# x loaded ahead of the first weights, and the first group's keys folded apart from its values

### Which function is being tuned?

```python
h = _layer_norm(x, ln1_scale, ln1_offset)
qh = (h @ wq + bq).reshape(b, q_len, H, K)
kh = (kv_in @ wk + bk).reshape(b, t, H, K)          # kv_in: the context
vh = (kv_in @ wv + bv).reshape(b, t, H, K)
kh = concatenate([kh, bias_k], axis=1); vh = concatenate([vh, bias_v], axis=1)
weights = softmax(einsum('bqhk,bthk->bhqt', qh, kh) / sqrt(K))
x = x + einsum('bhqt,bthk->bqhk', weights, vh).reshape(b, q_len, H * K) @ wo + bo
# a second such layer, h = gelu(layer_norm(x) @ w_fc1 + b_fc1) @ w_fc2 + b_fc2, then a latent attention block
```

### Which lines change?

The load of x goes from behind the first values' weights to directly behind the context; group 0's q, v, o weights come next after its k weights and the constants, and only then group 1's. TensorE runs eleven matmuls on the constant tile, puts x into PSUM, runs four more, projects the keys of group 0 alone, transposes the normalized x, runs two more, transposes the keys into a bank of their own (`LOG`), runs two more, and folds. The values of group 0, the logits of group 0, and then group 1 follow. The other engines take their work in the matching order; GpSimd copies the bias columns behind `root(0)`.

```diff
@@ -79,7 +79,7 @@
 WARM_BANK = (KV, FREE)
 
 
-TURNS = [("kv", 0), ("h", 0), ("kv", 1), ("kv", 2), ("p", 0), ("kv", 3), ("p", 1), ("kv", 4), ("p", 2), ("p", 3), ("kv", 5),
+TURNS = [("h", 0), ("kv", 0), ("kv", 1), ("kv", 2), ("p", 0), ("kv", 3), ("p", 1), ("kv", 4), ("p", 2), ("p", 3), ("kv", 5),
          ("h", 1), ("kv", 6), ("p", 4), ("p", 5), ("p", 7), ("h", 2)]
 FC1_PASSES = [(0, 0), (1, 0), (0, 1)]
 AHEAD, EARLY = 4, 2
@@ -87,7 +87,8 @@
 
 VALUES_BETWEEN = {5: (0, 0), 6: (0, 2), 7: (1, 0)}
 VALUES_AFTER = {5: (0, 1), 7: (1, 1)}
-WARM_UP = 10
+WARM_UP = 11
+WARM_X, WARM_K, WARM_Q = 4, 2, 2
 WARM_NORM, WARM_TURN = (5, 8), 5
 
 
@@ -294,13 +295,11 @@
                                  ).then_inc(sem(f"w{kind}_in{g % SLOTS}"), 16)
 
             sp.dma_start(ctxT[:], a["ctxT"].rearrange("(c p) n -> p c n", p=P)).then_inc(sem("ctx_in"), 16)
+            sp.dma_start(x_sb[:], x_dram).then_inc(sem("x_in"), 16)
             group_loads(0, "k")
             sp.dma_start(consts[:], a["consts"]).then_inc(sem("const_in"), 16)
-            group_loads(0, "v")
-            sp.dma_start(x_sb[:], x_dram).then_inc(sem("x_in"), 16)
-            group_loads(1, "kv")
-            group_loads(0, "qo")
-            group_loads(1, "qo")
+            group_loads(0, "qvo")
+            group_loads(1, KINDS)
 
             sp.wait_ge(sem("rowc_zero"), 1)
             sp.dma_start(rowc[0:1], a["bo"]).then_inc(sem("bo_in"), 16)
@@ -341,9 +340,6 @@
             nc.gpsimd.affine_select(out=ident[:], in_=ident[:], compare_op=ALU.not_equal, fill=1.0, base=0,
                                     pattern=[[-1, P]], channel_multiplier=1).then_inc(sem("ident_done"), 1)
 
-            pool.wait_ge(sem("const_in"), 16)
-            nc.gpsimd.tensor_copy(kT[:, :, T], const("biask")).then_inc(sem("bias_cols"), 1)
-
             def root(n):
 
                 pool.wait_ge(sem("vareps_done"), n + 1)
@@ -386,6 +382,8 @@
 
             pool.wait_ge(sem("pool_const"), 1)
             root(0)
+            pool.wait_ge(sem("const_in"), 16)
+            nc.gpsimd.tensor_copy(kT[:, :, T], const("biask")).then_inc(sem("bias_cols"), 1)
             query_bias(0); query_bias(1)
             pool.wait_ge(sem("bo_in"), 16)
             row_constant(0)
@@ -465,17 +463,18 @@
                     name, each = {"h": ("hT_done", DC), "kv": ("vT_done", 1), "p": ("ptl_done", 1)}[before]
                     pe.wait_ge(sem(name), each * (n + 1))
 
-            def A(g):
+            def A(g, kinds="kv"):
 
                 wait(pe, "kvraw_done", g)
-                for n, kind in enumerate("kv"):
+                for kind in kinds:
+                    n = "kv".index(kind)
                     w_in(pe, g, kind)
                     w = wring(g, kind).rearrange("p (i e c k) -> p i e c k", i=PAIRS, e=2, c=DC)
                     for c in range(DC):
                         for e in range(2):
                             ins = mm(ps[T * e:T * e + T, KV, n * GH * T:(n + 1) * GH * T].rearrange("p (i k) -> p i k", k=K),
                                      ctxT[:, c, :], w[:, :, e, c, :], c == 0, c == DC - 1)
-                ins.then_inc(sem("kv_mm"), 1)
+                ins.then_inc(sem("kv_mm" if kinds[-1] == "v" else "k_first_mm"), 1)
 
             def Tkv(g):
 
@@ -484,6 +483,21 @@
                     turn_bank_free("kv", g)
                 for i in range(2 * PAIRS):
                     ins = pe.transpose(ps[:, kv_bank(g), i * P:(i + 1) * P], kv_raw[:, g % 2, i * P:(i + 1) * P], ident[:])
+                ins.then_inc(sem("kvt_mm"), 1)
+
+            def turn_first_keys():
+
+                pe.wait_ge(sem("k_first_raw"), 1)
+                for i in range(PAIRS):
+                    ins = pe.transpose(ps[:, LOG, i * P:(i + 1) * P], kv_raw[:, 0, i * P:(i + 1) * P], ident[:])
+                ins.then_inc(sem("k_first_turned"), 1)
+
+            def turn_first_values():
+
+                pe.wait_ge(sem("kvraw_done"), 1)
+                turn_bank_free("kv", 0)
+                for i in range(PAIRS, 2 * PAIRS):
+                    ins = pe.transpose(ps[:, kv_bank(0), i * P:(i + 1) * P], kv_raw[:, 0, i * P:(i + 1) * P], ident[:])
                 ins.then_inc(sem("kvt_mm"), 1)
 
             def Bk(g):
@@ -589,12 +603,16 @@
             pe.wait_ge(sem("ctx_in"), 16)
             pe.wait_ge(sem("ident_done"), 1)
             pe.wait_ge(sem("pool_const"), 1)
-            A(0)
             X()
-            Tkv(0); A(1); turn_norm(0)
+            keep_warm(WARM_X, LOG)
+            A(0, "k")
+            turn_norm(0)
+            keep_warm(WARM_K, LOG + 1)
+            turn_first_keys()
+            keep_warm(WARM_Q, LOG + 1)
             pe.wait_ge(sem("const_in"), 16)
             pe.wait_ge(sem("bias_cols"), 1)
-            Bk(0); Tkv(1); C(0); Bk(1); E(0)
+            Bk(0); A(0, "v"); E(0); turn_first_values(); A(1); C(0); Tkv(1); Bk(1)
             for g in range(2, NG + 1):
                 A(g); C(g - 1); Tkv(g); E(g - 1); Ft(g - 2); Bk(g); Gv(g - 2)
             R(0); Ft(3); A(5); Gv(3); Tkv(5); C(4); Bk(5); turn_norm(1)
@@ -907,8 +925,13 @@
 
             act.wait_ge(sem("pool_const"), 1)
             A_(warm_act[:], ones[:, 0:1], ACT.Exp)
+            act.wait_ge(sem("k_first_mm"), 1)
+            A_(kv_raw[:, 0, 0:GH * T], ps[:, KV, 0:GH * T], ACT.Copy).then_inc(sem("k_first_raw"), 1)
             act.wait_ge(sem("const_in"), 16)
-            kv_out(0); kv_out(1); turned_norm(0); bqk_high(0); wk_hi(0); vw_hi(0); bqk_high(1); wk_hi(1); exp(0)
+            turned_norm(0); bqk_high(0); wk_hi(0)
+            act.wait_ge(sem("kv_mm"), 1)
+            A_(kv_raw[:, 0, GH * T:], ps[:, KV, GH * T:], ACT.Copy).then_inc(sem("kvraw_done"), 1)
+            exp(0); kv_out(1); vw_hi(0); bqk_high(1); wk_hi(1)
             for g in range(2, NG):
                 kv_out(g); vw_hi(g - 1); bqk_high(g); pt_hi(g - 2); exp(g - 1); wk_hi(g)
             kv_out(4); vw_hi(3); pt_hi(2); exp(3); wk_hi(4)
@@ -1018,6 +1041,13 @@
                     V.tensor_tensor(dst[:, heads_of(g), 0:T],
                                     ps[:, kv_bank(g), n * GH * T:(n + 1) * GH * T].rearrange("p (h t) -> p h t", t=T),
                                     bias[:, heads_of(g)].unsqueeze(2).broadcast_to([P, GH, T]), ALU.add).then_inc(sem(made), 1)
+
+            def first_turned(n, bank, turned, dst, bias, made):
+
+                dve.wait_ge(sem(turned), 1)
+                V.tensor_tensor(dst[:, heads_of(0), 0:T],
+                                ps[:, bank, n * GH * T:(n + 1) * GH * T].rearrange("p (h t) -> p h t", t=T),
+                                bias[:, heads_of(0)].unsqueeze(2).broadcast_to([P, GH, T]), ALU.add).then_inc(sem(made), 1)
 
             def wk_lo(g):
                 dve.wait_ge(sem("wkh_done"), g + 1)
@@ -1091,13 +1121,16 @@
                     V.tensor_tensor(hT_lo[:, m, :], hT[:, m, :], hT_hi[:, m, :].bitcast(F32), ALU.subtract
                                     ).then_inc(sem("hTl_done"), 1)
 
-            dve.wait_ge(sem("const_in"), 16)
-            V.tensor_tensor(bvd[:], const("bv"), const("biasv"), ALU.subtract).then_inc(sem("bvd_done"), 1)
             dve.wait_ge(sem("x_in"), 16)
             norm_stats(0)
             norm_rows(0)
+            dve.wait_ge(sem("const_in"), 16)
+            V.tensor_tensor(bvd[:], const("bv"), const("biasv"), ALU.subtract).then_inc(sem("bvd_done"), 1)
+            first_turned(0, LOG, "k_first_turned", kT, const("bk"), "kT_done")
+            norm_halves(0); wk_lo(0); maxima(0)
             dve.wait_ge(sem("bvd_done"), 1)
-            kv_turned(0); norm_halves(0); kv_turned(1); wk_lo(0); vw_lo(0); wk_lo(1); maxima(0); less_max(0); sums(0); weights(0)
+            first_turned(1, kv_bank(0), "kvt_mm", vT, bvd[:], "vT_done")
+            less_max(0); kv_turned(1); vw_lo(0); sums(0); weights(0); wk_lo(1)
             for g in range(2, NG):
                 kv_turned(g); vw_lo(g - 1); maxima(g - 1); pt_lo(g - 2); less_max(g - 1); sums(g - 1); weights(g - 1); wk_lo(g)
             kv_turned(4); vw_lo(3); maxima(3); less_max(3); pt_lo(2); sums(3); weights(3); wk_lo(4)
```

### What did one profiled run look like?

One profiled execution on the slowest core, in us unless ns is written; L12 is line 12 of the kernel. 1 busy time (PEld: TensorE's weight loads), 2 busy tenths in 40 slices (PEclk: granted clock), 3 DMA queues, 4 the chain that ended last, 5 costly groups with the idle time before them and its releaser, 6 DMA issues. The chain is left out here.

```text
span 174.2 us, 3062 instructions; the slowest of 8 cores (170.9 to 174.2 us)
## 1 busy us (share of the span) xinstructions
PE 158.4 (91%) x1159; PEld 124.0 (71%) x1161; DVE 106.4 (61%) x209; ACT 80.0 (46%) x146; POOL 82.6 (47%) x97
## 2 busy tenths in 40 slices
PE   6779899999999969999898789889979999988993
PEld 2237688889897747789696289769857566565993
DVE  0032847757691894897988785587786774015741
ACT  3012514333252331272459589736766548344620
POOL 4011493959980599469987691057991000001000
PEclk9999999999999996999999999999999999999999
DMA  6899999999999149999100000000000000000001
GB/s 96 250 319 338 318 347 319 329 317 355 322 314 292 54 120 384 249 231 292 58 0 0 0 0 4 0 0 0 0 4 0 2 4 0 0 0 0 4 0 60
DMA packets 6897, 23.42 MB, mean 134 GB/s; under 512 B 995, under 2 KB 2147, under 8 KB 6244
## 3 DMA queue, kind: packets, MB, share of 16 engines
q1 hardware_dynamic: 6884, 23.24, 43.3%
HBM read 22.98 MB, written 0.26 MB: 133 GB/s over the span
## 5 line engine op out<-in xcount | busy, mean ns | idle before, releaser
L384 POOL TENSOR_TENSOR rowc<-rowc,bvw 128x256 f32<-128x256 f32 x32 | 24.5, 765 | 2.5
L458 PE MATMUL ps<-ring,ctxT 128*64 128x256 f32 x128 | 18.2, 430 | 2.3 <-DMA ring<-in_wgroups 2.3
L350 POOL TENSOR_TENSOR rstd<-vareps,mhalf 128x2 f32<-128x2 f32 x4 | 2.8, 702 | 36.9 <-DVE vareps L1226 25.2
L458 PEld LDWEIGHTS ps<-kT,ring 128*128 128x128 f32 x128 | 14.9, 192 | 1.7 <-issue 1.7
L458 PE MATMUL ps<-kT,ring 128*128 128x65 f32 x128 | 15.3, 273 | 0.9 <-DVE WK_lo L1024 0.7
L458 PEld LDWEIGHTS ps<-ring,ctxT 128*64 128x64 f32 x128 | 9.3, 152 | 9.2 <-issue 3.9
L378 POOL TENSOR_TENSOR bvw<-ring,consts 128x1024 f32<-128x1024 f32 x8 | 15.6, 1949 | 0.4
L358 POOL TENSOR_TENSOR w_lo<-ring,w_hi 128x2048 fp32r<-128x2048 f32 x3 | 14.2, 4740 | 0.8 <-ACT w_hi L905 0.6
L874 ACT ACTIVATE kv_raw<-ps 128x512 f32<-128x512 f32 x8 | 4.8, 595 | 20.1 <-PE ps L458 20.1
L1198 DVE TENSOR_REDUCE mx<-ps 128x2 f32<-128x640 f32 x16 | 12.7, 820 | 0.9 <-PE ps L458 0.6
L980 ACT ACTIVATE plat<-ps 128x512 f32<-128x512 f32 x16 | 8.7, 595 | 7.8 <-PE ps L458 7.7
(11 more groups left out here) (166 smaller groups left out, 433.0 us busy)
## 6 DMA issues: line engine op xcount, KB each, us to landing
ring<-in_wgroups SPq DMA_DIRECT2D x32, 512.0 KB, 14.7
ring<-in_wmlp SPq DMA_DIRECT2D x4, 1024.0 KB, 7.7
l1w<-in_l1w SPq DMA_DIRECT2D x1, 1024.0 KB, 11.0
rows_bc<-in_rows SPq DMA_DIRECT2D x4, 128.0 KB, 10.7
x_sb<-in_x SPq DMA_DIRECT2D x1, 256.0 KB, 8.0
out<-out_sb SPq DMA_DIRECT2D x2, 128.0 KB, 1.8
consts<-in_consts SPq DMA_DIRECT2D x1, 99.0 KB, 6.1
ctxT<-in_ctxT SPq DMA_DIRECT2D x1, 64.0 KB, 2.0
```

The lines of the kernel that those rows point to most:

```text
L350: nc.gpsimd.tensor_tensor(rstd[:], vareps[:], mhalf[:].unsqueeze(1).broadcast_to([P, QT, 1]), ALU.pow).then_inc(sem("rstd_done"), 1)
L384: nc.gpsimd.tensor_tensor(rowc[:, g // NG], rowc[:, g // NG], bvw[:, h], ALU.add).then_inc(sem("rowc_done"), 1)
L458: return pe.matmul(o, w, r, start=start, stop=stop, **k)
```

### What were the times without the change?

| | |
|---|---|
| time, median of 3 runs | 176.39 us (176.0 to 176.62) |
| profiled execution: span of the slowest core (core 2) | 174.2 us; its own device time is not given |
| spans of the 8 cores | 170.9 to 174.2 us |
| TensorE busy | 158.4 us, 91% of the span |
| VectorE, ScalarE, GpSimd busy | 106.4, 80.0, 82.6 us |
| moved by DMA | 23.42 MB |

### What did the forecast say?

TensorE was taken to set the pace after the start. Fold near 12.2 us plus about 11.6 starts group 2 near 23.8 instead of 24.80 us; that 1.0 us, handed on whole, gives 175.4 us, range 174.4 to 176.9.

### What happened to the run time?

The edit saved 1.1% of the run time.

| | before | with the change |
|---|---|---|
| time, median | 176.39 us (176.0 to 176.62, 4 runs) | 174.56 us (173.65 to 174.94, 4 runs) |
| ratio, 95% interval | | 0.9891 (0.9863 to 0.9920) |
| profiled execution: its own time | not given | 174.94 us |
| its span, slowest core | 174.2 us (core 2) | 172.9 us (core 6) |
| spans of the 8 cores | 170.9 to 174.2 us | 170.4 to 172.9 us |

Timed again on another occasion, the changed kernel had 174.86 us (9 runs) beside 176.06 of the kernel before (18 runs), ratio 0.9941 (0.9905 to 0.9977). By these medians the change is worth 1.2 to 1.8 us, by the ratios 1.0 to 1.9. Ratios leave out executions that lie more than 1.5% above the kernel's fastest or in which a whole die was disturbed (four of the ten with the new order alone), and the medians of the experiments do not, so the two can differ by some tenths of a per cent.

The account below looks back on a forecast made before the run.

Parts of the forecast that it names:

- The fold, said to start near 12.2 us: Group 0's query fold, put directly behind the first keys: starts near 12.2 us instead of 16.88, 4.7 earlier.
- group 2 11.6 us behind it: The stretch from group 0's fold to the third group's projection: about 11.6 us instead of 7.92, with more work in it.
- the two waits of about half a microsecond: Behind the fold: logits wait about half a microsecond for the fold's low part, group 1's fold as much for keys.
- From there I expect the shift to be handed on whole: From the start of the third group's projection on: the 1.0 us gained there reaches the end undiminished.
- the forecast 23.8: Start of the third group's projection: near 23.8 us instead of 24.80, 1.0 us earlier.
- The added matmuls as a mere cost: Before the fold: eleven warm-ups at about 0.43 us each from 1.32 us, then four and four more, counted as time only.
- The strongest way to the other side: At the start: keys' weights 2 us later, group 1's keys wait longer; group 2 near 25.8 us, 177.4 us; slower 0.18.

### Why was the prediction right, and what it left out?

The forecast was 175.4 us, 1.0 faster, because the new order brings the first fold (query weights times keys), and with it the start of group 2, forward. Measured were 174.56 (1.8 faster) and, on the second occasion, 174.86 (1.2 faster). The direction and the size came out, but the order alone does not give them; that the number came so near is in part luck.

**The main cause.** With the change TensorE's waits in the first 16 us are shorter or filled, and its clock stays up. With the kernel before, TensorE waited 1.0 to 2.2 us for the first weights and, on seven cores, 0.4 to 2.0 us for the next ones, and on seven of eight cores it ran the values' projection at the lower of its two levels (eight projections in 1.97 us instead of 1.08), on some after a fall of the granted clock to 0.57 in the stretch from 8 to 16 us. With the change, x's addition and the added matmuls stand in those waits; both halves of the first projection take 1.08 to 1.10 us on all eight cores (on one only after x's addition and four added matmuls at the lower level), and group 2 starts 1.2 us earlier on the mean (24.63 to 23.39 us). Adding matmuls alone, with the old order, brought 0.55% (0.23 to 0.86) and moved that start to 23.70 us. The new order alone moved it further, to 23.07 us on the mean of the eight cores, and yet brought nothing (ratio 1.0002, 0.9948 to 1.0055; median of all ten executions 177.15 us beside 176.26): one core in its profiled execution waited 3.05 us for the query weights, lost its clock and ended at 175.2 us while the others ended near 171.0. So the clock is what the gain needs: the order gains only where the clock does not fall. The added matmuls make such a fall rare and do not rule it out: in a variant with them that moved one step of GpSimd, a core's clock fell behind a wait of 1.54 us for the query weights, while cores of the changed kernel waited 1.80 and 1.96 us there and kept it. Whether the whole change is better than the filling alone is not settled: 0.9941 (0.9905 to 0.9977) and 0.9891 (0.9863 to 0.9920) for the one, 0.9945 (0.9914 to 0.9977) for the other, with other executions of the kernel before.

**The time is the slowest of eight cores.** Of the kernel before, 65 of 192 cores in 24 executions on one occasion and 59 of 144 in 18 on another had a mean granted clock below 0.985, with mean spans of 173.6 and 173.4 us; with the change it was 0 of 32 and 1 of 72. (In the profiled execution before, the three cores below 0.985, at 0.979, are ones whose clock fell in the first 16 us; of the other executions only the mean is known.) The slowest core of an execution was one of these in 30 of the 42 executions before, in 1 of 13 with the change, in 1 of 10 with the added matmuls alone and in 9 of 10 with the order alone. Cores whose mean clock was 0.995 or more needed about the same with both kernels, 171.2 to 171.3 us before and 171.3 to 171.5 after. The gain comes from cores that are no longer slow. The two profiled executions by themselves do not show it: their slowest cores start group 2 at 24.80 us before and 24.95 with the change, and differ by a later fall of the clock (110.0 against 108.1 us from the first logits of layer 2 to the end), told of in the last section.

**The fold, said to start near 12.2 us and group 2 11.6 us behind it: the first by luck, the second rightly.** On the eight cores the fold started at 10.76 to 13.34 us, mean 11.8. But the prediction's own terms do not give 12.2: 8.8 us to the end of the first four added matmuls, 1.97 for the keys' half, four more added matmuls at 0.43 and six transposes at the 0.15 that it takes for them further on make 13.4, and then group 2 would have started near 25.0 us, no earlier than before. The measured start is made of other terms. On core 2 the keys' half started at 8.11 us and took 1.08, and transposes and added matmuls took 1.84; three other cores waited 1.1 to 2.0 us for the query weights, which the prediction had not counted. The way from the fold to group 2 was 11.60 to 11.62 us on all eight cores: the values' half, group 1's projection and the two waits of about half a microsecond (0.46 and 0.56 us in the trace) were sized well.

**"From there I expect the shift to be handed on whole": wrong by half a microsecond.** The way from group 2 to the logits of layer 2 grew from 39.35 to 39.87 us on every core. GpSimd, which makes the query bias, came late to it behind the first row constant; ScalarE waited for it with the softmax weights still in PSUM, and TensorE waited for those. With these two steps of ScalarE exchanged, the way was 39.34 to 39.41 us again on five cores; on the other three the clock fell or a projection took longer. The sum ended near the measured time although it held this error, since another one lay against it: group 2 started at 23.39 us on the mean, 0.4 earlier than the forecast 23.8.

**The added matmuls as a mere cost: wrong.** The prediction took them at 0.43 us each, the rate of the beginning, and gave them no effect on the steps around them. Four of them took 1.03 us on core 2, and without them the clock fell behind a wait, as told above. The rows that told of this were there and were read as plain durations: eight projections in 1.97 us at 6.77 us, and sixteen of the same shape in 1.95 us at 24.80. Read as a rate, the first is half the second, so the beginning ran at the lower level. The sum holds both rates side by side: 1.97 us for the keys' half and 1.0 for the values' half, which is as much work.

**The strongest way to the other side did not happen; one core came late by another.** It was to be x's load pushing the keys' weights 2 us back and group 2 to 25.8 us. On the eight cores the keys' projection started at 7.42 to 10.39 us, against 6.70 to 7.95 before, and behind x's addition and the added matmuls TensorE waited for these weights 0.34 us at most in the profiled execution. On core 6 it was x itself that came late, at 6.71 us; the clock rose late too, and group 2 started at 24.95 us.

### What carries over to other kernels?

Compare the duration of the same matmul at the start and in the middle of a kernel before counting instructions: half the rate means that the work ahead of it has not brought the clock up, or that a wait has let it fall. An order that starts useful work earlier can open a new wait for a load, and on several cores the metric takes the one where that wait is longest; a few matmuls on constant data in the wait held the clock here on nearly all cores, for some tenths of a microsecond on those that would not have needed them (171.3 to 171.5 us of span with the change, 171.0 with the order alone, on cores whose clock stayed up). And when work moves forward on one engine, look at the engines whose steps are issued in order: the step they meet first may now be the late one.

### What did the runs show of the hardware that was not expected?

The granted clock in the records does not show the low level of the beginning. Core 2 of the kernel before runs eight projections in 1.97 us at 6.77 and in 1.98 at 10.04 us, and its stretches say full clock:

```profile
0.00:8.00 8.00, 5.68 (x16) 2.20 (x18) 0.17 (x1) 1.49 (x2) 2.10 (x12) 1.00 0.71 158
8.00:16.00 8.00, 6.70 (x34) 3.76 (x32) 2.64 (x10) 0.60 (x1) 1.44 (x3) 1.00 1.03 328
```

The durations decide. The Trainium skill ("TensorE: Matmul & The Clock Gate", Part 1, caveats under "Seeing it yourself") warns that these records have been seen to be unreliable, and this trace agrees.

A clock also falls late in a kernel that otherwise keeps TensorE busy. Behind the wait of 1.64 us for the normalized x of layer 2, which every core has, cores 0 and 2 of the kernel before were granted half the clock between 66 and 68 us; from the first logits of layer 2 to the end they needed 110.0 us, the others 108.2 to 108.6. Core 2 of the kernel before in that stretch, and core 2 with the change, which kept its clock:

```profile
62.50:70.00 7.50, 5.86 (x35) 4.29 (x33) 5.09 (x8) 1.24 (x2) 6.89 (x8) 0.77 0.89 301
```

```profile
62.50:70.00 7.50, 7.46 (x59) 5.95 (x60) 5.93 (x11) 1.12 (x2) 6.60 (x7) 1.00 1.00 271
```
In the profiled execution of the changed kernel on the second occasion, cores 2 and 3 fell too (109.6 and 109.7 us to the end), so the change does not rule it out. Both had a mean clock of 0.990 there, and in eight of the nine executions of that occasion the slowest core had one of 0.985 to 0.990; that this late fall is now what sets the time is likely, but only the profiled execution shows where the clock fell.
